# K/V and Q projections as seven-product block units on all eight cores, with the gate/up stage moved ahead of the output projection

### What is the reference?

```python
xn = _layernorm(x)                     # x: (8, 2048, 2048)
Xn = _layernorm(xn, gamma, beta)
Q, K, V = jnp.split(Xn @ W_in + b_in, 3, axis=-1)          # W_in: 2048 x 6144
K = _rotary(K, 1024); V = _rotary(V, 1024)
A = jnp.sum(_cos_sim(K) * _cos_sim(V), axis=-2)            # sum over the tokens
A = 0.5 * A + 0.5
s = (A[:, None, :] * Q) @ W_out + b_out + xn
h = _silu(xn @ Wgate.T) * (xn @ Wup.T)                     # 5632 hidden columns
g = _silu(h @ Wdown.T)                                     # int32 weights, minus 128, times a scale
return x + s * g
```

### What does the change do?

- K and V become 28 block units of seven products and 8 plain units (128 columns by 512 tokens of K and of V, 16 matmuls each). A block unit takes one 128-column tile of K and of V as the two rows and 1024 tokens. Q becomes 16 block units, each with two of its column tiles as the two rows.
- The order of the stages is K/V, Q, gate/up, output projection, down. Q goes to DRAM and is loaded back ahead of the output projection.
- Squares are no longer row sums: ScalarE squares 128 x 512, GpSimd adds the squares into an accumulator (four adds in a K/V unit), and 16 matmuls with an all-ones operand sum the accumulator over the partitions, in two bf16 parts.
- The token sums run on VectorE as products with an accumulated output, during gate/up; the 80 matmuls are gone. The rotated part is made there too, by GpSimd, from products stored by the K/V units.
- Weights have three slots in place of two, with three sum blocks and two differences in place in place of five sum blocks. The first pass of gate/up takes 8 tiles on one half of the tokens, then on the other.
- Product j always uses bank j; the eighth bank is for transposes and norms. The transposes for gate/up are placed between products of Q and of gate/up. The output projection goes round all eight banks.
- Of the down weights, the first block and eight hidden-activation tiles are loaded during the output projection.

```diff
-PROBLEMS = tuple((m, p) for m in range(NHT - 2) for p in range(2)) + tuple(
-    (m, p) for p in range(2) for m in (NHT - 2, NHT - 1))
+PLAIN = ((0, 0), (1, 0), (0, 1), (1, 1), (2, 0), (3, 0), (2, 1), (3, 1))
+KV_UNITS = tuple(("kv", m, 0) for m in range(4, 8)) + tuple(("kv", m, 1) for m in range(7, -1, -1)) + tuple(
+    ("kv", 8 + 2 * r + o, p) for r in range(4) for p in range(2) for o in range(2))
+Q_UNITS = tuple(("q", j, 0) for j in range(8)) + tuple(("q", j, 1) for j in range(7, -1, -1))
+GU_FIRST = 8
+GU_UNITS = tuple(("gu", m, 0) for m in range(GU_FIRST)) + tuple(("gu", m, 1) for m in range(GU_FIRST - 1, -1, -1)) + tuple(
+    ("gu", m, p) for m in range(GU_FIRST, NHT - 2) for p in range(2)) + tuple(
+    ("gu", m, p) for p in range(2) for m in (NHT - 2, NHT - 1))
+UNITS = KV_UNITS + Q_UNITS + GU_UNITS
...
     def prog_sync(e):
...
+        for i in range(GB, NU):
...
+            if i == NU - 3:
+                e.wait_ge(t_m, 7 * (NU - 2))
+                for il in range(14):
+                    load_q(il)
+        e.wait_ge(t_m, 7 * NU)
+        load_q(14)
+        load_q(15)
...
+            if t in (20, 24, 28, 32):
+                load_hT((t - 20) // 4, 0)
             e.wait_ge(v_s, t + 1)
-            e.dma_start(s_scr[t // 16, t % 16], xs[t % 5]).then_inc(d_ss[t % 5], 16)
+            e.dma_start(s_scr[t // 16, t % 16], xs[t % 4]).then_inc(d_ss[t % 4], 16)
+            if t in (51, 54, 57, 59):
+                e.wait_ge(t_y, t + 1)
+                load_hT((51, 54, 57, 59).index(t) + 4, 0)
...
     def prog_gpsimd(e):
...
+        def add_square(k, kv, n):
+            part = sqacc[:, kv, n * 512:(n + 1) * 512]
+            e.wait_ge(a_sq, k + 1)
+            e.wait_ge(g_sq, k)
+            e.tensor_tensor(part, part, sqb[k % 2], ALU.add).then_inc(g_sq, 1)
...
+        def unit(i):
+            stage, m, p = UNITS[i]
+            s = cset(i)
+            e.wait_ge(a_m4, i + 1)
+            e.wait_ge(a_m5, i + 1)
+            if i >= 1:
+                e.wait_ge(v_m145, i)
+            e.tensor_tensor(m45, m4s, m5s, ALU.subtract).then_inc(g_m45, 1)
+            scale_next_xn(i, (0, 1, 2))
+            for k in range(6, len(LOADS)):
+                if LOADS[k][3] == NPL + i - 1:
+                    load_w(k)
+            e.wait_ge(v_c21, i + 1)
+            e.wait_ge(v_c12, i + 1)
+            wait_block_free(e, "c22", i)
+            e.tensor_tensor(c22[s], c12[s], c21[s], ALU.subtract).then_inc(g_dif, 1)
+            if stage == "kv":
+                add_square(sq_at(i), 1, 2 * p)
+                add_square(sq_at(i) + 1, 0, 2 * p + 1)
...
+            e.tensor_tensor(c22[s], c22[s], m145, ALU.add).then_inc(g_c22, 1)
...
+            if stage == "kv":
+                add_square(sq_at(i) + 2, 0, 2 * p)
+                add_square(sq_at(i) + 3, 1, 2 * p + 1)
...
+            if t in (10, 12, 14, 28):
+                load_wd(0, (10, 12, 14, 28).index(t))
...
+        e.wait_ge(t_y, 64)
         e.wait_ge(v_s, 64)
...
         for n in range(1, 6):
             if n >= 2:
                 e.wait_ge(t_d, (8, 16, 40, 48)[n - 2])
             for s in range(4):
-                if n == 1:
-                    e.wait_ge(d_hT[4 + s], 16)
                 load_wd(n, s)
     def prog_vector(e):
...
+        def product_a(q, m, s):
+            wait_pst(q)
+            e.scalar_tensor_tensor(pst[q % 4], c11[s], fK[:, m:m + 1], c21[s],
+                                   ALU.add, ALU.mult).then_inc(v_p, 1)
...
+        def weights(k):
+            (stage, _), s, n, _, _ = LOADS[k]
+            e.wait_ge(d_w[s], 32 * n)
+            a, b, w = wA[s], wB[s], wS[s]
+            if stage == "gu":
+                for buf in (a, b):
+                    flat = buf.rearrange("p k c -> p (k c)")
+                    ins = e.tensor_scalar(flat, flat, -128.0, None, ALU.add)
+                own(ins)
+            e.tensor_tensor(w[:, 0], b[:, 0:8], b[:, 8:16], ALU.add)
+            e.tensor_tensor(w[:, 1], a[:, 0:8], a[:, 8:16], ALU.add)
+            own(e.tensor_tensor(w[:, 2], a[:, 0:8], b[:, 8:16], ALU.add))
+            e.tensor_tensor(b[:, 0:8], b[:, 0:8], a[:, 0:8], ALU.subtract)
+            e.tensor_tensor(a[:, 8:16], a[:, 8:16], b[:, 8:16], ALU.subtract).then_inc(v_wf, 1)
...
+        def token_sum(src, col, p, dst):
+            return e.scalar_tensor_tensor(dst, src, 1.0, wtok[:, p * 1024:(p + 1) * 1024],
+                                          ALU.mult, ALU.mult, accum_out=accS[:, p, col:col + 1])
...
     def prog_tensor(e):
...
+        def unit(i):
+            _, _, p = UNITS[i]
+            s = USE_SLOT[NPL + i]
+            a, b, w = wA[s], wB[s], wS[s]
+            n = x_set(i)
...
+            e.wait_ge(v_wf, summed(i))
+            if first_of_set(i):
+                e.wait_ge(v_b, 5 * n + 4)
+            e.wait_ge(*((a_m4, i) if i >= 1 else (a_pl, 14)))
+            product(i, 0, b[:, 8:16], x_21m11)
+            if i >= 1:
+                e.wait_ge(a_m5, i)
+            product(i, 1, w[:, 1], x_22)
...
+        for s in range(8):
+            transposes_x2(s)
+        for u in range(NPL):
+            plain(u, 0)
+            plain(u, 1)
+            if u < 2:
+                for kg in range(4):
+                    transposes_x2(8 + 4 * u + kg)
+        for i in range(NU):
+            unit(i)
```

More of the change, by code:

```diff
@@ new lines, with plan_weights @@
+GU_FIRST = 8
[3 more added lines that the diff above has]
+UNITS = KV_UNITS + Q_UNITS + GU_UNITS
+NKV = len(KV_UNITS)
+NQ = len(Q_UNITS)
+NGU = len(GU_UNITS)
+QB = NKV
+GB = NKV + NQ
+NU = len(UNITS)
+NSLOT = 3
+def plan_weights():
+    tiles = [("kv", m) for m, _ in PLAIN] + [u[:2] for u in UNITS]
+    held, last, count = [None] * NSLOT, [-1] * NSLOT, [0] * NSLOT
+    use_slot, use_load, loads = [], [], []
+    load_in = [None] * NSLOT
+    for u, tile in enumerate(tiles):
+        if tile in held:
+            s = held.index(tile)
+        else:
+            s = last.index(min(last))
+            count[s] += 1
+            load_in[s] = len(loads)
+            loads.append((tile, s, count[s], last[s], u))
+            held[s] = tile
+        last[s] = u
+        use_slot.append(s)
+        use_load.append(load_in[s])
+    return use_slot, use_load, loads
@@ new lines, with pst_index, rot, rot_odd @@
+USE_SLOT, USE_LOAD, LOADS = plan_weights()
+NPL = len(PLAIN)
+FIRST_SUMMED = next(k for k, ld in enumerate(LOADS) if ld[4] >= NPL)
+def pst_index():
+    at, q = [], NPL
+    for i in range(NKV):
+        at.append(q)
+        q += 4 if rot_odd(i) else 2
+    return at, q
+def rot(i):
+    return UNITS[i][0] == "kv" and UNITS[i][1] >= 8
+def rot_odd(i):
+    return rot(i) and UNITS[i][1] % 2 == 1
+PST_AT, NPST = pst_index()
+def cset(i):
+    return 1 if rot_odd(i) else 0
+def before_in_set(i):
+    for k in range(i - 1, -1, -1):
+        if cset(k) == cset(i):
+            return k
+    return None
@@ new lines @@
+X2_SLOTS = {}
+for _k in range(4):
+    X2_SLOTS[("plain", (4, 4, 5, 5)[_k], (0, 1, 0, 1)[_k])] = 16 + _k
+for _k in range(3):
+    X2_SLOTS[("plain", (6, 7, 7)[_k], (1, 0, 1)[_k])] = 20 + _k
+X2_SLOTS[("unit", 0, 0)] = 23
+for _k in range(4):
+    X2_SLOTS[("unit", 0, 3 + _k)] = 24 + _k
+    X2_SLOTS[("unit", 1, 3 + _k)] = 28 + _k
+XN_SLOTS = {}
+_s = 0
+for _half in range(2):
+    _first = QB + 8 if _half == 0 else GB
+    for _u in range(6):
+        for _j in ((1, 3, 5) if _u < 4 else (1, 4)):
+            XN_SLOTS[(_first + _u, _j)] = _s
+            _s += 1
@@ L35, in build_program @@
+XH_LOADS = xh_loads()
 def build_program():
@@ new lines, in prog_sync, with load_q @@
+        for u in range(NPL):
+            store_plain(u)
+            if u + 9 < NT:
+                load_x(u + 9)
+        for i in range(NKV):
+            store_kv(i)
+        for i in range(QB, GB):
+            for s in XH_LOADS.get(i, ()):
+                load_xh(s)
+            store_q(i)
+        def load_q(il):
+            if il == 0:
+                for b in range(4):
+                    e.wait_ge(d_qs[b], 16 * NQ)
+            e.dma_start(qT[:, il], q_scr[il]).then_inc(d_q[il], 16)
@@ new lines, in add_plain @@
+        def add_plain(u):
+            _, n = PLAIN[u]
+            if u == 0:
+                e.wait_ge(g_self, 1)
+            add_square(2 * u, 0, n)
+            add_square(2 * u + 1, 1, n)
+        e.dma_start(idtb, ident_in).then_inc(d_id, 16)
+        load_w(0)
+        e.memset(sqacc.rearrange("p a t -> p (a t)"), 0.0).then_inc(g_self, 1)
+        scale_x2(0)
+        load_w(1)
+        scale_x2(1)
+        scale_x2(2)
+        scale_x2(3)
+        scale_x2(4)
+        load_w(2)
+        scale_x2(5)
@@ new lines, in scale_next_xn, with scale_xn @@
+        def scale_next_xn(i, products):
+            for j in products:
+                step = XN_SLOTS.get((i, j))
+                if step is not None and step + 2 < 32:
+                    scale_xn(step + 2)
+        def scale_xn(step):
+            t = step // 2
+            if step >= 2:
```

(314 more changed lines are left out.)

1314 lines of the change are left out of this document (571 added, 743 removed).

### Where does the old version spend its time?

One profiled execution on the slowest core, in us unless ns is written; L12 is line 12 of the kernel. 1 busy time (PEld: TensorE's weight loads), 2 busy tenths in 40 slices (PEclk: granted clock), 3 DMA queues, 4 the chain that ended last, 5 costly groups with the idle time before them and its releaser, 6 DMA issues.

```text
span 2738.4 us, 36816 instructions; the slowest of 8 cores (2725.9 to 2738.4 us)
## 1 busy us (share of the span) xinstructions
PE 2629.7 (96%) x12432; PEld 1198.5 (44%) x12432; DVE 1249.6 (46%) x1981; ACT 528.1 (19%) x1028; POOL 586.7 (21%) x529
## 2 busy tenths in 40 slices
PE   4999899999999999999999999999999589999999
PEld 2444344444444444444444444444444234444444
DVE  4742466400154576666655666665662133222332
ACT  2532233211111112222222222222211000000000
POOL 2420000000022233443343443344431000000000
PEclk9999999999999999999999999999999799999999
DMA  7851622443256633323333323336428947555652
GB/s 165 212 98 44 133 68 68 99 86 110 75 149 171 164 104 68 67 58 64 70 70 66 67 58 65 70 70 113 84 53 229 185 142 150 173 191 114 161 149 70
DMA packets 192811, 298.22 MB, mean 109 GB/s; under 512 B 105969, under 2 KB 118385, under 8 KB 184945
## 3 DMA queue, kind: packets, MB, share of 16 engines
q0 software_dynamic: 23760, 114.34, 24.5%
q1 hardware_dynamic: 168866, 181.53, 22.0%
HBM read 343.03 MB, written 67.12 MB: 150 GB/s over the span
## 4 chain that ended last, share of the span: by engine, by line
PE 90%; DMA 5%; DVE 2%; another core or an unknown queue 2%; issue 1%; POOL 0%; SPq 0%; ACT 0%; DVEq 0%; POOLq 0%; ACTq 0%
PE ps L1016 37%; PE ps L1058 19%; PE ps L1008 8%; PE ps L979 8%; PE ps L918 8%; PE ps L929 8%; DMA out<-s_f 1%; DMA wkB<-wk 1%; DMA rop<-rope 1%; PE ps L961 1%; PE ps L904 1%; PE ps L991 0%; DMA wuB<-wu 0%; DMA x_f<-x 0%
## 5 line engine op out<-in xcount | busy, mean ns | idle before, releaser
L1058 PE MATMUL ps<-wdB,hT 128*128 128x512 bf16 x2816 | 614.6, 382 | 38.6 <-DVE wdB L718 38.6
L1016 PE MATMUL ps<-sumB,wsB 128*128 128x512 bf16 x2112 | 470.2, 379 | 0.0
L1058 PEld LDWEIGHTS ps<-wdB,hT 128*128 128x128 bf16 x2816 | 276.5, 98 | 376.5 <-issue 48.1
L1016 PE MATMUL ps<-xnT,wsB 128*128 128x512 bf16 x1408 | 319.4, 380 | 0.0
L1016 PEld LDWEIGHTS ps<-sumB,wsB 128*128 128x128 bf16 x2112 | 206.7, 98 | 249.2
L918 PE MATMUL ps<-wkB,xn2T 128*128 128x512 bf16 x1024 | 238.4, 386 | 29.0 <-DVE kb L566 13.5
L1008 PE MATMUL ps<-woB,qT 128*128 128x512 bf16 x1024 | 234.8, 383 | 8.1 <-DVE woB L654 7.2
L929 PE MATMUL ps<-wvB,xn2T 128*128 128x512 bf16 x1024 | 233.0, 381 | 0.0
L979 PE MATMUL ps<-xn2T,wqB 128*128 128x512 bf16 x1024 | 222.6, 379 | 0.0
L1016 PEld LDWEIGHTS ps<-xnT,wsB 128*128 128x128 bf16 x1408 | 138.2, 98 | 167.6 <-issue 2.7
L512 POOL TENSOR_TENSOR c<-c,m 128x512 f32<-128x512 f32 x88 | 142.9, 1624 | 253.3 <-DVE m L747 253.3
(11 more groups left out here) (91 smaller groups left out, 2164.9 us busy)
## 6 DMA issues: line engine op xcount, KB each, us to landing
wdB<-wd POOLq DMA_DIRECT2D x24, 1408.0 KB, 22.3
wgB<-wg POOLq DMA_DIRECT2D x44, 512.0 KB, 6.3
wuB<-wu POOLq DMA_DIRECT2D x44, 512.0 KB, 8.6
h_scr<-hst SPq DMA_DIRECT2D x176, 128.0 KB, 2.0
hT<-h_scr SPq DMA_DIRECT2D x16, 1408.0 KB, 8.0
x_t<-x SPq DMA_DIRECT2D x16, 1024.0 KB, 9.6
x_y<-x SPq DMA_DIRECT2D x64, 256.0 KB, 3.9
s_scr<-xs SPq DMA_DIRECT2D x64, 256.0 KB, 2.5
```

The lines of the kernel that those rows point to most:

```text
L1016: ins = e.matmul(bank(i, j), a[:, k, :], b[:, k, :], start=(k == 0), stop=(k == 7))
L1058: ins = e.matmul(ps[t % 8], hT[il][:, k, :], wdB[SLOT_OF[n]][:, k, :], start=(k == order[0] * SEG), stop=(k == order[3] * SEG + SEG - 1))
```

### How long did it take before?

| | |
|---|---|
| time, median of 3 (all) | 2771.14 us (2738.38, 2771.14, 2771.89) |
| the profiled execution | 2738.38 us, span 2738.4 us on core 7; cores 2725.9 to 2738.4 |
| TensorE matmul | 2629.7 us busy (96%), 12432 instructions |
| VectorE, ScalarE, GpSimd | 1249.6 (46%), 528.1 (19%), 586.7 us (21%) |
| DMA | 298.22 MB in packets, mean 109 GB/s; HBM read 343.03 MB, written 67.12 MB |
| chain that ended last | TensorE 90%, DMA 5%, VectorE 2% |

### Did it help?

The edit cost 10.3% of the run time.

The changed kernel takes 3037.66 us (median of 4 runs), 1.103 times the kernel before (95% interval 1.095 to 1.112): slower. The profiled execution took 3035.78 us, its span is 3034.2 us on core 5, and its mean TensorE clock over the cores lies at 0.944 to 0.948 of full speed against 0.985 to 0.988 before.

What follows compares the result with a forecast made beforehand. The prediction took TensorE to bound the stages that change. From 2738 us it took 90 for matmuls and 30 at down's entry, and added 35 (start 15, output projection 15, seams 5): 2653, predicted as 2650, from 2605 to 2710.

Steps and rivals of the forecast that it cites:

- The other engines keep up with a K/V unit: K/V units: GpSimd needs 9 to 11.5 us of a unit's 12.1, the tightest margin; VectorE's work is shorter.
- Gate/up stays as it was: Gate/up: the prediction's sum holds no gain or loss for this stage.
- The strongest way to the other side: K/V units: GpSimd's adds bring a unit to 16 us, adding 110 us; with 30 us more DMA waits, 2790 us.
- 416 matmuls fewer, 90 us: K/V, Q and token sums: 416 fewer matmuls on TensorE's path save 90 us.
- The start costs 15 us: Start: the first matmul waits for four tiles of x in place of one, about 15 us longer.
- The entry into down gives 30 us back: Entry into down: first block of down weights and eight hidden tiles come during the output projection, saving 30 us.
- The output projection costs 15 us more by its traffic: Output projection: Q, down weights and hidden tiles come as added traffic, about 15 us.

### Why was the prediction wrong?

The forecast was 2650 us, from 2605 to 2710, faster by over 2% with a chance of 0.82; measured were 3037.66 us, 1.103 times the time before.

The main cause of the slowdown is that VectorE makes the weight sums of a new tile late in the unit just before its first use, behind the combination of the fifth of its seven products. TensorE has then under three microseconds of work left, and the sums take 4.9 us in gate/up, with the offsets taken off first, and about 5.4 in a K/V unit. So it waited for them 73 times, 220.3 us in all. Behind 48 of these waits the first product of eight matmuls took over 1.73 us, up to 3.4, some 60 us in all (an estimate, summed from the timeline). With that one call moved to the head of the same unit, and nothing else, the kernel fell from 3036 to 2831 us, 205 of the 296 us between the spans of the profiled executions. The kernel before, with its own sums in gate/up moved to the late place, rose by 131 us.

The forecast step by step:

- *The other engines keep up with a K/V unit, since their work per unit is below 12.1 us.* This is the step that failed. The durations were about right: from 200 to 300 us VectorE was busy for 65% and GpSimd for 71%. But it compared amounts of work and never asked when the sums are ready against when the next unit starts. In VectorE's program the call that makes the sums of the next unit came to stand behind the fifth product's combination. In the kernel before the same sums were ready 3.1 us early; in the changed one they were 2.7 us late in a K/V unit. With the call back at the head of the unit, start and K/V took 570.0 us in place of 616.1.
- *Gate/up stays as it was.* The forecast had no term for it at all, and it got 221 us longer (1075.3 to 1296.5), three quarters of the 296 us. Its units were unchanged in matmuls, but the sums moved there too, from the head of the unit. Put back, they gave 159 of the 221 us back.
- *The strongest way to the other side: GpSimd's adds bring a K/V unit to 16 us.* A K/V unit with a new tile did take 16.9 us, but GpSimd was not full, and with the adds cut to 8 of 512 columns the kernel still took 2974.77 us. The adds cost 55 to 61 us, mainly in another way than I had put it: they stretch VectorE's operations beside them, 6.1 us for a tile's sums against 3.4. The Trainium skill's page "SBUF — State Buffer", under "Who interferes with whom", says that a VectorE instruction with both inputs in SBUF contends with a GpSimd instruction that reads SBUF. By that the adds had to touch the sums, and the trace agrees: 0.68 us alone, up to 1.76 us beside an add.
- *416 matmuls fewer, 90 us.* The count is right. The gain did not show: with the sums moved and the adds left out, start and K/V took 524.7 us, more than the 516.8 before. The matmuls removed there are worth 48 us (224 at 0.216), so about 56 us went elsewhere. They went at the start: in its first 200 us that kernel did 616 TensorE instructions against 880 before, 57 us at 0.216 each.
- *The start costs 15 us, since the first matmul waits for four tiles.* The first K matmul began at 40.5 us, as before (39.9); that reason was wrong, and the size too. The loss came later. In its first 200 us TensorE did 630 instructions, against 880 before: about 54 us at 0.216 each. The trace shows waits for the normalized x (45.9 us in 7, the longest 18.8; before, 19.3 us in 2) and its transposed copies (32 us in 10; before, 5), with the clock at 0.89 (0.97 before). I did not take this chain apart in a run.
- *The entry into down gives 30 us back.* Right, and more, 45 us: down with its entry went from 659.2 to 614.2 us, and its 2816 matmuls ran without a wait.
- *The output projection costs 15 us more by its traffic.* Near in size: 246.4 to 264.1 us, with a DMA share of 0.88 (0.59 before) and stores of 18 to 23 us among the waits of the chain. But 256 transposes had left the stage, about 14 us by the 0.44 us that eight of them take, so its own loss was nearer 32 us. TensorE waited 37.1 us for its weights there, against 7.2 before.

What stays open: with the sums at the head and no adds the kernel takes 2775.72 us, still 31 us over the kernel before on that chip (2744.99). The stage times put it at the start, at gate/up (63 us longer than before, with 16 transpose steps of its own and 30 us of waits for sums) and at the output projection (19 us), against the gain in Q (9) and down (45); none of these was tested by itself.

### What carries over to other kernels?

Full engines are not the only limit: for each operand that one engine prepares for another, read off the timeline when it is ready and when its first user could start, and keep some time in hand (here 3.1 us in hand went without a wait in gate/up of the kernel before, and the same sums 2.1 us too late for 43 tiles cost it 131 us). When a change turns pairs of units with one weight tile into units with a tile each, or moves a preparation inside a unit, that margin has to be checked first. On TensorE a wait may cost more than its length, so price a late operand with the slower product that may stand behind it; and before work is put on an idle GpSimd, see which VectorE operations will run at that moment.

### What did the runs show of the hardware?

- Granted clock: behind a wait of 2.94 us eight matmuls of the changed kernel needed 3.05 us, near the 1.2 GHz level for most of them; at 2.4 GHz they need 1.73. The length of one wait does not tell which it will be: in the kernel before with late sums, 18 of 38 waits of 2.0 to 2.1 us were followed by 1.72 us and 20 by up to 3.4 us. The mean clock of 0.945 was in good part made of such short losses; it rose to 0.966 when 52 of the 73 waits were gone.
- VectorE beside GpSimd: a 128x1024 bf16 sum took 0.68 us alone and up to 1.76 us beside a 128x512 f32 add, and two such adds took 3.41 us there where one alone takes 1.26. Both engines lose. Without the adds the same VectorE instructions of the K/V units took 242 us in place of 306.
